# Column sums behind the product: VectorE starts on bank 0 alone, sums the squares of banks 0, 5, 6 and 7, and GpSimd adds those of banks 1 to 4

## The chip, the core and the metric

The kernel runs on one core of a Trainium2 chip. TensorE (PE) multiplies, VectorE (DVE), ScalarE (ACT) and GpSimd (POOL) work element by element, and SyncE (SP) issues the transfers. Each engine runs its own list of instructions in order and waits on semaphores for the others. The metric is the device time of one execution in microseconds.

## The reference

Four layers follow each other, each of the form x = x + conv(group_norm(x)) on an array of 128 x 128 positions and 32 channels, all in float32. Within a layer, every position is normalised over its 32 channels, projected to two operands with sigmoid gates (and, in three layers, a mask), and the two operands are multiplied channel by channel as 128 x 128 matrices. The product is then normalised over its 32 channels and projected out, and an output gate scales it:

```python
AT = jnp.einsum('bqrc,bkrc->bqkc', Q, K)   # 32 channels, each a 128x128x128 product
AT = _ln(AT, g_out, b_out)                 # mean and variance over the 32 channels of a position
return (AT @ wv1 + bv1) * V                # V is the output gate
```

What the change touches is the middle line: for each of the 128 x 128 positions the sum of the 32 products and the sum of their 32 squares. In the third layer (layer 2, counted from 0) the gate is applied before the last projection; in layer 1 the gate is computed from the product itself.

## The kernel before

Everything stays on the chip between the load of x and the store of the result. A partition is one of the 128 rows of the product; a tile of the product has 128 partitions and, along them, 128 positions times 32 channels. All work is issued from five lists written out by hand, one for each engine, in a loop over the four layers; semaphores alone order them, and no scheduler moves anything.

**The product, by banks.** The 32 channels are done in eight "banks" of four channels (`NB = 8`, `CB = 4`). PE writes bank b into PSUM bank `in_ps[:, b % 4]` with eight matmul instructions in the profile (L991). ACT then issues two instructions for it: a copy into the tile `product` (L448) and a square into one of four buffers, `sq2[:, b % SQ]` (L455, `SQ = 4`). Each of the two adds 1 to the semaphore `s_prodsb`. PE may write bank b + 4 when both have read bank b.

**The sums over channels.** The plain sums of banks 6 and 7 are made by PE (`PE_SUMS = 2`, L998, into `sum_ps`). Those of banks 0 to 5 are made by DVE in `sums(first, end, to)`, one reduction for the banks from `first` to `end - 1` (L717). The squares of the banks in `POOL_SQUARES` are added by POOL, one 128x512 addition for each bank after the first (L344), into two buffers `sq2_sum` that lie in the tile `sig`; one DVE reduction (L738) then sums the result over the channels. The squares of the other banks are summed by DVE in `squares(b, to)` (L721), which adds 1 to `s_part_sq`. The partial sums lie in `part` (SBUF) or `in_psum` (quarters of one PSUM bank) and are merged by `add` (L724). Since sq2 has four buffers, ACT must wait, before it squares bank 4 + k, until whoever reads the square of bank k has done so.

**Behind the sums**, on DVE: `n_mean` (L749) and `n_both` (L752) and the term of the last bank (L757) give the variance, then nine steps over two halves give the reciprocal root `rs2` (the steps from L526 to L540 in layers 0 and 3, from L768 to L783 in layers 1 and 2). In layer 2, DVE first gives out the mean (L747), and POOL subtracts it from the product (L358). Then `norm_product(t)` (L808) writes the normalised product z2, of which the first four or five tiles come at once; PE transposes them (L1035), ACT brings them back (L481; L477 in layer 2), PE projects (L1044; L1051 in layer 2), DVE adds the shift and multiplies by the gate (L837), and POOL adds to x (L367).

**Beside that**, PE fills the time behind the product with the output gates still missing (`project_gate`, L963; ACT's sigmoid is L404). In layer 1 it instead transposes the raw product back (L1016), and its gates are projected from that (L1021).

The list of DVE behind the product is:

```python
sums(0, 2, in_psum[0])
n = sums(2, 4, part[:, 0, 0])
squares(3, in_psum[2])
vector.wait_ge(dve, n)
add(in_psum[1], part[:, 0, 0], in_psum[0])
n = sums(4, NB - PE_SUMS, part[:, 0, 1])
squares(6, part[:, 1, 0])
...
n_pool = mark(vector.tensor_reduce(part[:, 1, 1], sq2_sum[:, len(POOL_SQUARES) % 2], AX.X, ALU.add))
```

Of the kernel before, what the change touches and what calls it, by code (L numbers as in the profile page):

```python
# [33 lines left out]
ALU = mybir.AluOpType  # L34
ACT = mybir.ActivationFunctionType
AX = mybir.AxisListType
# [13 lines left out]
NB = C * N // CH  # L50
CB = C // NB
LAYERS = 4
SQ = 4
POOL_SQUARES = (0, 1, 2, 4, 5)
PE_SUMS = 2
POOL_NORMS = (3, 0, 0, 3)
EARLY_GATES = 3
# [22 lines left out]
def build(nc, x_d, mask_d, const_d, w_in_d, w_out_d, vec_d, bias_d, out_d):  # L80
    with ExitStack() as ctx:
        def sb(name, shape, dt=F32):
            return ctx.enter_context(nc.sbuf_tensor(name, shape, dt))

        def sem(name):
            return ctx.enter_context(nc.semaphore(name))
# [42 lines left out]
        sq2 = sb("sq2", [P, SQ, N, CB])  # L129
        part = sb("part", [P, 2, 4, N])  # L130
        sums2 = sb("sums2", [P, 2, 2, N])
# [24 lines left out]
        sq2_sum = sig[:].rearrange("p h b o -> p h (b o)").rearrange("p h (i c) -> p h i c", c=CB)  # L156
# [23 lines left out]
        dve = sem("dve")  # L180
# [23 lines left out]
        s_part_sq = sem("s_part_sq")  # L204
        s_sq2 = sem("s_sq2")
# [23 lines left out]
        def chunk(a, t):  # L229
            return a[:, CH * t:CH * (t + 1)]  # L230
# [5 lines left out]
        def parts_bank(l):  # L236

            bank = ps[:, 0 if GATE_FROM_PRODUCT[l] else 3]
            return [bank[:, N * n:N * (n + 1)] for n in (1, 2, 3, 0)]
# [46 lines left out]
        def _(pool):  # L286
# [15 lines left out]
            def expand_operands(l):  # L302
                pool.tensor_tensor(w_operand[:, l], w_in[:, l, 0:2 * O].unsqueeze(1).broadcast_to([P, R, 2 * O]),
                                   own_in_pair.unsqueeze(2).broadcast_to([P, R, 2 * O]), ALU.mult).then_inc(s_wexp, 1)

            def expand_gates(l):
                by_group(w_gate[:, l], w_in[:, l, 2 * O:NW], C).then_inc(s_wgate, 1)
# [13 lines left out]
            for l in range(LAYERS):  # L321
                if MASKED[l]:
                    for n in range(2 * T):
                        if n in MASKED_BY_DVE:
                            continue
                        if l == 0 and 1 <= n < LAYERS:

                            expand_operands(n)
                            expand_gates(n)
                        pool.wait_ge(s_op, 2 * T * l + n + 1)  # L330
                        if n % 2 and n // 2 + 1 <= BURSTS:

                            pool.wait_ge(s_root, BURSTS * l + n // 2 + 1)
                        half = operands[:, :, IH * n:IH * (n + 1)]
                        m = mask[:, l, IH * n:IH * (n + 1)].unsqueeze(1).broadcast_to([P, O, IH])
                        pool.tensor_tensor(half, half, m, ALU.mult).then_inc(s_masked, 1)  # L336

                adds = len(POOL_SQUARES) - 1
                for n, b in enumerate(POOL_SQUARES[1:], 1):
                    pool.wait_ge(s_prodsb, 2 * (NB * l + b + 1))  # L340
                    if n >= 2:
                        pool.wait_ge(s_sq2, adds * l + n - 1)
                    now = sq2[:, 0] if n == 1 else sq2_sum[:, n % 2]
                    pool.tensor_tensor(sq2_sum[:, (n + 1) % 2], now, sq2[:, b % SQ], ALU.add).then_inc(s_sq2, 1)  # L344

                for t in range(T - POOL_NORMS[l], T):
                    if t == T - POOL_NORMS[l]:
                        pool.wait_ge(s_rs2_pool, sum(n > 0 for n in POOL_NORMS[:l + 1]))
                    i = slice(IC * t, IC * (t + 1))
                    pool.tensor_tensor(z2[:, i], product[:, i], rs2[:, i].unsqueeze(2).broadcast_to([P, IC, C]),  # L350
                                       ALU.mult).then_inc(s_z2_pool, 1)

                if GATE_FIRST[l]:
                    pool.wait_ge(s_mean, 1)
                    pool.wait_ge(s_prodsb, 2 * NB * (l + 1) - 1)
                    for t in range(T):
                        i = slice(IC * t, IC * (t + 1))
                        pool.tensor_tensor(product[:, i], product[:, i], mean[:, i].unsqueeze(2).broadcast_to([P, IC, C]),  # L358
                                           ALU.subtract).then_inc(s_centred, 1)
                if GATE_FROM_PRODUCT[l]:  # L360
                    for t in range(T - 1):
                        pool.wait_ge(s_prodT, t + 1)
                        pool.tensor_tensor(chunk(xT, t), chunk(xT, t), chunk(prodT, t), ALU.add).then_inc(s_xp, 1)
                    pool.wait_ge(s_xp, T - 1)
                for t in range(T - 1):
                    pool.wait_ge(s_y, T * l + t + 1)
                    pool.tensor_tensor(chunk(xT, t), chunk(xT, t), chunk(y, t), ALU.add).then_inc(s_xnew, 1)  # L367
# [3 lines left out]
        def _(act):  # L371
            act.wait_ge(s_set, 2)
            act.activation(warm[:], warm_in[:], ACT.Sigmoid)
            for l in range(LAYERS):
# [70 lines left out]
                for b in range(NB):  # L445
                    act.wait_ge(s_prod, NB * l + b + 1)
                    bank = in_ps[:, b % 4].rearrange("p (c i) -> p c i", c=CB)
                    act.activation(product[:, :, CB * b:CB * (b + 1)], bank.rearrange("p c i -> p i c"),  # L448
                                   ACT.Copy).then_inc(s_prodsb, 1)

                    if b in (4, 5, 6):
                        act.wait_ge(s_sq2, (len(POOL_SQUARES) - 1) * l + max(1, b - 4))
                    elif b == 7:
                        act.wait_ge(s_part_sq, 3 * l + 1)
                    act.activation(sq2[:, b % SQ], bank.rearrange("p c i -> p i c"), ACT.Square).then_inc(s_prodsb, 1)  # L455


# [53 lines left out]
        def _(vector):  # L511
            done = [0]

            def mark(ins):
                done[0] += 1
                ins.then_inc(dve, 1)
                return done[0]
# [57 lines left out]
            for l in range(LAYERS):  # L575
# [14 lines left out]
                n = mark(vector.tensor_scalar(guess.bitcast(I32), gvar[:].bitcast(I32), -0.5, GUESS, ALU.mult, ALU.add))  # L590
# [4 lines left out]
                n = mark(vector.scalar_tensor_tensor(step, term, -STEP_A, guess, ALU.add, ALU.mult))  # L595
                vector.wait_ge(dve, n)
                n = mark(vector.scalar_tensor_tensor(term, step, step, gvar_b[:], ALU.mult, ALU.mult))
# [115 lines left out]
                in_psum = parts_bank(l)  # L713

                def sums(first, end, to):
                    vector.wait_ge(s_prodsb, 2 * (NB * l + end) - 1)
                    return mark(vector.tensor_reduce(to, product[:, :, CB * first:CB * end], AX.X, ALU.add))  # L717

                def squares(b, to):
                    vector.wait_ge(s_prodsb, 2 * (NB * l + b + 1))  # L720
                    vector.tensor_reduce(to, sq2[:, b % SQ], AX.X, ALU.add).then_inc(s_part_sq, 1)  # L721

                def add(to, one, other):
                    return mark(vector.tensor_tensor(to, one, other, ALU.add))  # L724

                sums(0, 2, in_psum[0])
                n = sums(2, 4, part[:, 0, 0])
                squares(3, in_psum[2])
                vector.wait_ge(dve, n)
                add(in_psum[1], part[:, 0, 0], in_psum[0])  # L730
                n = sums(4, NB - PE_SUMS, part[:, 0, 1])
                squares(6, part[:, 1, 0])
                vector.wait_ge(dve, n)
                n_sum = add(sums2[:, 0, 1], part[:, 0, 1], in_psum[1])
                vector.wait_ge(s_part_sq, 3 * l + 2)
                n_sq = add(in_psum[2], part[:, 1, 0], in_psum[2])
                vector.wait_ge(s_sq2, (len(POOL_SQUARES) - 1) * (l + 1))
                n_pool = mark(vector.tensor_reduce(part[:, 1, 1], sq2_sum[:, len(POOL_SQUARES) % 2], AX.X, ALU.add))  # L738
                vector.wait_ge(dve, n_sum)
                vector.wait_ge(s_prod_sum, l + 1)  # L740
                total, total_sq = (sums2[:, n, 0] for n in range(2))
                n_total = add(total, sums2[:, 0, 1], sum_ps)
                vector.wait_ge(dve, n_pool)
                n_sq = add(total_sq, part[:, 1, 1], in_psum[2])
                vector.wait_ge(dve, n_total)
                if GATE_FIRST[l]:
                    vector.tensor_scalar(mean[:], total, 1.0 / C, None, ALU.mult).then_inc(s_mean, 1)  # L747
                now = in_psum[3] if ROOT_IN_PSUM[l] else var2[:]
# [3 lines left out]
                n_both = mark(vector.scalar_tensor_tensor(now, total_sq, 1.0 / C, now, ALU.mult, ALU.add))  # L752

                halves = slice(0, N // 2), slice(N // 2, N)
                vector.wait_ge(s_part_sq, 3 * (l + 1))
                vector.wait_ge(dve, n_both)
                last_step = [mark(vector.scalar_tensor_tensor(now[:, i], part[:, 1, 2, i], 1.0 / C, now[:, i], ALU.mult,  # L757
                                                              ALU.add)) for i in halves]
# [363 lines left out]
```

## Time and profile before

| what | value |
|---|---|
| median of 3 runs | 307.55 us (307.28 to 307.95) |
| time of the profiled execution | 308.12 us |
| its span, first to last instruction | 306.3 us |
| PE busy | 268.6 us (88%) |
| DVE busy | 242.7 us (79%) |
| ACT busy | 180.1 us (59%) |
| POOL busy | 139.7 us (46%) |
| L717 (plain sums) | 12 instructions of 1.22 to 1.23 us |
| chain that ended last, by engine | DVE 42%, PE 39%, ACT 8%, issue 4%, POOL 2%, DMA 2% |

The profiled execution lies 0.57 us above the median of the runs; 1.82 us of it are outside its span. The shares are averages over stages with different limits, so they say little about one place: behind each of the four products, the engine that ends last has to be read from that stage. "Issue" in the chain is time in which the engine waited for nothing that the profile shows.

### The profile page before, as it was taken

The numbers are of one execution on the slowest core, as the hardware profiler recorded it, in microseconds if no ns is written. First come the engines' busy times: TensorE is split into PE (matmuls) and PEld (weight loads), VectorE is DVE, ScalarE is ACT, GpSimd is POOL, SyncE is SP. The second block draws the span as 40 slices with busy tenths as digits, with TensorE's granted clock in tenths as the row PEclk, the third lists the DMA queues.
The fourth block names the chain that finished last, engine by engine and source line by source line (L and its number), as shares of the span: only waits on it lengthen the run. The fifth ranks groups of instructions, "written<-read, shape, count | busy, mean of one in ns | idle before, by whom it ended". The sixth has DMA issues, their size and how long they took to land.

```text
span 306.3 us, 4801 instructions
## 1 busy us (share of the span) xinstructions
PE 268.6 (88%) x1598; PEld 188.2 (61%) x1598; DVE 242.7 (79%) x732; ACT 180.1 (59%) x313; POOL 139.7 (46%) x125
## 2 busy tenths in 40 slices
PE   4789988999977997799998799799798989999894
PEld 2577765694526786595553678659352667759451
DVE  3747997689887999669588799966999599955964
ACT  1155855687316875396650687559593569669641
POOL 0221668264910367567492027756885000004385
PEclk9877999999999999999999999999999799999999
DMA  7500000000000000000000000000000000000015
GB/s 224 197 0 3 0 0 0 3 2 1 0 0 0 2 2 2 0 3 0 0 0 2 1 0 2 0 2 0 1 3 0 0 0 3 0 2 0 0 71 205
DMA packets 3050, 5.62 MB, mean 18 GB/s; under 512 B 466, under 2 KB 594, under 8 KB 3027
## 3 DMA queue, kind: packets, MB, share of 16 engines
q1 hardware_dynamic: 3026, 5.33, 5.1%
q8 instruction: 13, 0.21, 0.3%
q14 instruction: 11, 0.08, 0.1%
HBM read 3.23 MB, written 2.10 MB: 17 GB/s over the span
## 4 chain that ended last, share of the span: by engine, by line
DVE 42%; PE 39%; ACT 8%; issue 4%; POOL 2%; DMA 2%; SPq 1%; DVEq 0%
DVE operands L644 8%; PE ps L935 7%; DVE zp L637 6%; PE ps L991 5%; PE ps L1044 5%; DVE rs L616 5%; PE ps L911 5%; PE ps L963 3%; PE ps L1035 3%; DVE bn L817 3%; POOL xT L367 2%; DVE root L532 2%; ACT product L448 2%; PE ps L1021 2%; PE ps L919 2%
## 5 line engine op out<-in xcount | busy, mean ns | idle before, releaser
L336 POOL TENSOR_TENSOR operands<-operands,mask 128x512 f32<-128x512 f32 x42 | 53.5, 1288 | 67.2 <-DVE operands L644 46.5
L935 PE MATMUL ps<-w_operand,zT 64*128 64x256 f32 x512 | 66.2, 392 | 1.2 <-DVE operands L644 0.6
L935 PEld LDWEIGHTS ps<-w_operand,zT 64*128 64x128 f32 x512 | 49.1, 187 | 11.9 <-issue 9.5
L644 DVE TENSOR_TENSOR operands<-ps,sig 128x512 f32<-128x512 f32 x64 | 42.2, 683 | 9.1 <-ACT sig L399 8.9
L399 ACT ACTIVATE sig<-ps 128x512 f32<-128x512 f32 x64 | 38.1, 596 | 18.9 <-PE ps L935 18.9
L381 ACT ACTIVATE xg<-xT,gbias,gscale 128x512 f32<-128x512 f32 (+1 forms) x32 | 24.6, 780 | 34.4 <-DVE gbias L604 34.4
L911 PEld LDWEIGHTS ps<-const,xg 128*128 128x128 f32 x256 | 33.8, 207 | 11.2 <-issue 4.6
L911 PE MATMUL ps<-const,xg 128*128 128x128 f32 x256 | 38.4, 300 | 2.1 <-ACT xg L381 1.5
L367 POOL TENSOR_TENSOR xT<-xT,operands 128x512 f32<-128x512 f32 x28 | 35.8, 1287 | 3.9 <-DVE operands L837 2.6
L616 DVE TENSOR_REDUCE rs<-sq 128x16 f32<-128x512 f32 x32 | 21.8, 680 | 14.3 <-ACT sq L388 14.2
L919 PE MATMUL ps<-const,zp 128*128 128x128 f32 x128 | 21.1, 288 | 13.0 <-DVE zp L637 12.9
L991 PEld LDWEIGHTS ps<-operands 128*128 128x128 f32 x256 | 29.0, 192 | 5.7 <-issue 5.2
L991 PE MATMUL ps<-operands 128*128 128x128 f32 x256 | 29.5, 276 | 2.8 <-DVE operands L685 2.8
L392 ACT ACTIVATE zT<-ps,inv_c 128x512 f32<-128x512 f32 x32 | 21.9, 685 | 16.8 <-PE ps L919 16.8
L344 POOL TENSOR_TENSOR sig<-sq 128x512 f32<-128x512 f32 x4 | 5.1, 1274 | 57.0 <-ACT sq L455 57.0
L861 PE MATMUL ps<-xT 128*128 128x512 f32 x50 | 27.6, 687 | 3.8 <-DMA xT<-in_x 3.8
L919 PEld LDWEIGHTS ps<-const,zp 128*128 128x128 f32 x128 | 13.9, 143 | 22.0 <-DVE zp L637 20.2
L1035 PEld LDWEIGHTS ps<-const,operands 128*128 128x128 f32 x128 | 15.3, 141 | 18.3 <-issue 15.9
L837 DVE SCALAR_TENSOR_TENSOR operands<-ps,out_shift,gateT 128x512 f32<-128x512 f32 x24 | 18.0, 749 | 10.1 <-PE ps L1044 5.5
L388 ACT ACTIVATE sq<-ps 128x512 f32<-128x512 f32 x32 | 19.1, 596 | 10.8 <-PE ps L911 10.6
L1044 PE MATMUL ps<-zp,w_out 128*128 128x512 f32 x48 | 24.6, 605 | 0.7 <-ACT zp L481 0.7
L448 ACT ACTIVATE product<-ps 128x512 f32<-128x512 f32 x32 | 21.6, 674 | 5.7 <-PE ps L991 5.7
(118 smaller groups left out, 449.2 us busy)
## 6 DMA issues: line engine op xcount, KB each, us to landing
xT<-in_x SPq DMA_DIRECT2D x8, 256.0 KB, 5.2
out<-xT SPq DMA_DIRECT2D x8, 256.0 KB, 2.0
w_in_raw<-in_w_in SPq DMA_DIRECT2D x1, 320.0 KB, 5.4
w_out_raw<-in_w_out SPq DMA_DIRECT2D x1, 320.0 KB, 5.8
const<-in_const SPq DMA_DIRECT2D x1, 259.0 KB
mask<-in_mask SPq DMA_DIRECT2D x1, 192.0 KB, 5.5
vec<-in_vec SPq DMA_DIRECT2D x1, 10.5 KB
bias_row<-in_bias SPq DMA_DIRECT2D x1, 2.5 KB
```

What stands on the lines that cost most here:

```text
L336: pool.tensor_tensor(half, half, m, ALU.mult).then_inc(s_masked, 1)
L367: pool.tensor_tensor(chunk(xT, t), chunk(xT, t), chunk(y, t), ALU.add).then_inc(s_xnew, 1)
L399: act.activation(sig[:, h].rearrange("p b (o k) -> p b o k", k=G), half_of(h, 1), ACT.Sigmoid).then_inc(s_sig, 1)
L448: act.activation(product[:, :, CB * b:CB * (b + 1)], bank.rearrange("p c i -> p i c"), ACT.Copy).then_inc(s_prodsb, 1)
L616: vector.tensor_reduce(rs[:, p % 3], sq[:, p % 2], AX.X, ALU.add).then_inc(s_red, 1)
L644: vector.tensor_tensor(to, half_of(h, 0), sig[:, h].rearrange("p b (o g) -> p b o g", g=G), ALU.mult).then_inc(s_op, 1)
L861: pe.matmul(bank, xT[:, 0:P], chunk(xT, 0), start=True, stop=True)
L911: last = pe.matmul(pos_ps[:, p % 3, s], xg[:, p % 2, s], centre, start=True, stop=True)
L919: last = pe.transpose(zt_ps[:, N * b:N * (b + 1)], zp[:, p % 2, G * b:G * (b + 1)], ident)
L935: last = pe.matmul(to, z, w_operand[own, l], start=True, stop=True)
L991: last = pe.matmul(in_ps[:, b % 4, N * c:N * (c + 1)], operands[:, C + ch], operands[:, ch], start=True, stop=True)
L1044: pe.matmul(out_ps[:, t % 2], w_out[:, l].rearrange("p g c -> p (g c)"), z2T[:, t % 2], start=True, stop=True).then_inc(s_out, 1)
```

## The change

The first reduction of DVE takes bank 0 alone (`sums(0, 1)`) and the later ones banks 1 and 2, 3 and 4, and 5, so that there are four reductions of the product where there were three. DVE sums the squares of banks 0, 5, 6 and 7 (before: 3, 6 and 7); POOL adds those of banks 1 to 4, in three additions (before: 0, 1, 2, 4 and 5, in four). The merges get two more additions and another order, and ACT's waits for the four buffers follow the new readers.

```diff
@@ -51,7 +51,8 @@
 CB = C // NB
 LAYERS = 4
 SQ = 4
-POOL_SQUARES = (0, 1, 2, 4, 5)
+POOL_SQUARES = (1, 2, 3, 4)
+DVE_SQUARES = (0, 5, 6, 7)
 PE_SUMS = 2
 POOL_NORMS = (3, 0, 0, 3)
 EARLY_GATES = 3
@@ -340,7 +341,7 @@
                     pool.wait_ge(s_prodsb, 2 * (NB * l + b + 1))
                     if n >= 2:
                         pool.wait_ge(s_sq2, adds * l + n - 1)
-                    now = sq2[:, 0] if n == 1 else sq2_sum[:, n % 2]
+                    now = sq2[:, POOL_SQUARES[0] % SQ] if n == 1 else sq2_sum[:, n % 2]
                     pool.tensor_tensor(sq2_sum[:, (n + 1) % 2], now, sq2[:, b % SQ], ALU.add).then_inc(s_sq2, 1)
 
                 for t in range(T - POOL_NORMS[l], T):
@@ -448,10 +449,10 @@
                     act.activation(product[:, :, CB * b:CB * (b + 1)], bank.rearrange("p c i -> p i c"),
                                    ACT.Copy).then_inc(s_prodsb, 1)
 
-                    if b in (4, 5, 6):
-                        act.wait_ge(s_sq2, (len(POOL_SQUARES) - 1) * l + max(1, b - 4))
-                    elif b == 7:
-                        act.wait_ge(s_part_sq, 3 * l + 1)
+                    if b == 4:
+                        act.wait_ge(s_part_sq, len(DVE_SQUARES) * l + 1)
+                    elif b > 4:
+                        act.wait_ge(s_sq2, (len(POOL_SQUARES) - 1) * l + max(1, b - 5))
                     act.activation(sq2[:, b % SQ], bank.rearrange("p c i -> p i c"), ACT.Square).then_inc(s_prodsb, 1)
 
 
@@ -723,25 +724,33 @@
                 def add(to, one, other):
                     return mark(vector.tensor_tensor(to, one, other, ALU.add))
 
-                sums(0, 2, in_psum[0])
-                n = sums(2, 4, part[:, 0, 0])
-                squares(3, in_psum[2])
+                n_first = sums(0, 1, in_psum[0])
+                squares(0, in_psum[2])
+                n = sums(1, 3, part[:, 0, 0])
                 vector.wait_ge(dve, n)
-                add(in_psum[1], part[:, 0, 0], in_psum[0])
-                n = sums(4, NB - PE_SUMS, part[:, 0, 1])
-                squares(6, part[:, 1, 0])
+                n_first = add(in_psum[1], part[:, 0, 0], in_psum[0])
+                n = sums(3, 5, part[:, 0, 1])
+                n_last = sums(5, NB - PE_SUMS, part[:, 0, 2])
                 vector.wait_ge(dve, n)
-                n_sum = add(sums2[:, 0, 1], part[:, 0, 1], in_psum[1])
-                vector.wait_ge(s_part_sq, 3 * l + 2)
-                n_sq = add(in_psum[2], part[:, 1, 0], in_psum[2])
+                n_sum = add(in_psum[0], part[:, 0, 1], in_psum[1])
+                squares(5, part[:, 1, 0])
+                vector.wait_ge(dve, n_sum)
+                n_sum = add(sums2[:, 0, 1], part[:, 0, 2], in_psum[0])
+                vector.wait_ge(s_part_sq, len(DVE_SQUARES) * l + 2)
+                add(in_psum[2], part[:, 1, 0], in_psum[2])
+                squares(6, part[:, 1, 1])
                 vector.wait_ge(s_sq2, (len(POOL_SQUARES) - 1) * (l + 1))
-                n_pool = mark(vector.tensor_reduce(part[:, 1, 1], sq2_sum[:, len(POOL_SQUARES) % 2], AX.X, ALU.add))
+                n_pool = mark(vector.tensor_reduce(part[:, 1, 3], sq2_sum[:, len(POOL_SQUARES) % 2], AX.X, ALU.add))
+                vector.wait_ge(s_part_sq, len(DVE_SQUARES) * l + 3)
+                vector.wait_ge(dve, n_pool - 1)
+                n_sq = add(in_psum[2], part[:, 1, 1], in_psum[2])
                 vector.wait_ge(dve, n_sum)
                 vector.wait_ge(s_prod_sum, l + 1)
                 total, total_sq = (sums2[:, n, 0] for n in range(2))
                 n_total = add(total, sums2[:, 0, 1], sum_ps)
                 vector.wait_ge(dve, n_pool)
-                n_sq = add(total_sq, part[:, 1, 1], in_psum[2])
+                vector.wait_ge(dve, n_sq)
+                n_sq = add(total_sq, part[:, 1, 3], in_psum[2])
                 vector.wait_ge(dve, n_total)
                 if GATE_FIRST[l]:
                     vector.tensor_scalar(mean[:], total, 1.0 / C, None, ALU.mult).then_inc(s_mean, 1)
@@ -752,7 +761,7 @@
                 n_both = mark(vector.scalar_tensor_tensor(now, total_sq, 1.0 / C, now, ALU.mult, ALU.add))
 
                 halves = slice(0, N // 2), slice(N // 2, N)
-                vector.wait_ge(s_part_sq, 3 * (l + 1))
+                vector.wait_ge(s_part_sq, len(DVE_SQUARES) * (l + 1))
                 vector.wait_ge(dve, n_both)
                 last_step = [mark(vector.scalar_tensor_tensor(now[:, i], part[:, 1, 2, i], 1.0 / C, now[:, i], ALU.mult,
                                                               ALU.add)) for i in halves]
```

DVE's list in layer 0, from the first reduction behind the product to the merge that completes the plain sum; ps is a PSUM target, part and sums2 are in SBUF, sq2 holds the squares, sig what POOL added. Before:

```order
L717 TENSOR_REDUCE ps<-product 128x128 [waits s_prodsb]
L717 TENSOR_REDUCE part<-product 128x128 [waits s_prodsb]
L721 TENSOR_REDUCE ps<-sq2 128x128 [waits s_prodsb]
L724 TENSOR_TENSOR ps<-part,ps 128x128 [waits dve]
L717 TENSOR_REDUCE part<-product 128x128 [waits s_prodsb]
L721 TENSOR_REDUCE part<-sq2 128x128 [waits s_prodsb]
L724 TENSOR_TENSOR sums2<-part,ps 128x128 [waits dve]
L724 TENSOR_TENSOR ps<-part,ps 128x128 [waits s_part_sq]
L738 TENSOR_REDUCE part<-sig 128x128 [waits s_sq2]
L724 TENSOR_TENSOR sums2<-sums2,ps 128x128 [waits s_prod_sum,dve]
```

With the change (line numbers are one to five higher there):

```order
L718 TENSOR_REDUCE ps<-product 128x128 [waits s_prodsb]
L722 TENSOR_REDUCE ps<-sq2 128x128 [waits s_prodsb]
L718 TENSOR_REDUCE part<-product 128x128 [waits s_prodsb]
L725 TENSOR_TENSOR ps<-part,ps 128x128 [waits dve]
L718 TENSOR_REDUCE part<-product 128x128 [waits s_prodsb] x2
L725 TENSOR_TENSOR ps<-part,ps 128x128 [waits dve]
L722 TENSOR_REDUCE part<-sq2 128x128 [waits s_prodsb]
L725 TENSOR_TENSOR sums2<-part,ps 128x128 [waits dve]
L725 TENSOR_TENSOR ps<-part,ps 128x128 [waits s_part_sq]
L722 TENSOR_REDUCE part<-sq2 128x128 [waits s_prodsb]
L743 TENSOR_REDUCE part<-sig 128x128 [waits s_sq2]
L725 TENSOR_TENSOR ps<-part,ps 128x128 [waits dve,s_part_sq]
```

Before, the third row reads the square of bank 3 and the sixth that of bank 6; with the change the second row reads bank 0's, and those of banks 5 and 6 both stand behind the last reduction of the product. Behind DVE's last reduction of the product (the fifth row before; the second of the "x2" row with the change) four rows stood up to and with POOL's sum (L738); now there are six up to that (L743), and a further merge follows it.

ACT's list in layer 0, the copies and squares of banks 4 to 7. Before:

```order
L448 ACTIVATE product<-ps 128x128x4 [waits s_prod]
L455 ACTIVATE sq2<-ps 128x512 [waits s_sq2]
L448 ACTIVATE product<-ps 128x128x4 [waits s_prod]
L455 ACTIVATE sq2<-ps 128x512 [waits s_sq2]
L448 ACTIVATE product<-ps 128x128x4 [waits s_prod]
L455 ACTIVATE sq2<-ps 128x512 [waits s_sq2]
L448 ACTIVATE product<-ps 128x128x4 [waits s_prod]
L455 ACTIVATE sq2<-ps 128x512 [waits s_part_sq]
```

With the change:

```order
L449 ACTIVATE product<-ps 128x128x4 [waits s_prod]
L456 ACTIVATE sq2<-ps 128x512 [waits s_part_sq]
L449 ACTIVATE product<-ps 128x128x4 [waits s_prod]
L456 ACTIVATE sq2<-ps 128x512 [waits s_sq2]
L449 ACTIVATE product<-ps 128x128x4 [waits s_prod]
L456 ACTIVATE sq2<-ps 128x512 [waits s_sq2]
L449 ACTIVATE product<-ps 128x128x4 [waits s_prod]
L456 ACTIVATE sq2<-ps 128x512 [waits s_sq2]
```

The instructions keep their places. The square of bank 4 now waits for a reduction of DVE (`s_part_sq`) where it waited for POOL, and that of bank 7 for POOL (`s_sq2`) where it waited for DVE.

## Rows read from the trace of the kernel before

**Rows 1.** Chain that ended last, whole span: start us, us, what.

```profile
...
220.32 0.69 DVE operands L808
221.14 2.36 PE ps L1035 x16
...
290.05 0.60 DVE operands L808
290.79 0.64 PE ps L1035 x4
...
```

**Rows 2.** Timeline of ACT behind layer 3's product: start us, us, instruction, [idle before].

```profile
277.03 0.60 ACT L448 ACTIVATE product<-ps 128x512 f32<-128x512 f32 x1 [0.29 <-PE ps L991]
...
278.95 0.63 ACT L448 ACTIVATE product<-ps 128x512 f32<-128x512 f32 x1
...
280.86 0.69 ACT L448 ACTIVATE product<-ps 128x512 f32<-128x512 f32 x1
...
281.81 0.71 ACT L448 ACTIVATE product<-ps 128x512 f32<-128x512 f32 x1
...
284.20 0.78 ACT L455 ACTIVATE sq<-ps 128x512 f32<-128x512 f32 x1
```

**Rows 3.** Timeline of DVE there, up to `n_both` (L752).

```profile
278.64 1.23 DVE L717 TENSOR_REDUCE ps<-product 128x128 f32<-128x1024 f32 x1 [3.08 <-ACT product L448]
280.60 1.22 DVE L717 TENSOR_REDUCE part<-product 128x128 f32<-128x1024 f32 x1 [0.73 <-ACT product L448]
281.74 0.68 DVE L721 TENSOR_REDUCE ps<-sq 128x128 f32<-128x512 f32 x1
...
284.03 0.69 DVE L721 TENSOR_REDUCE part<-sq 128x128 f32<-128x512 f32 x1 [0.25 <-ACT sq L455]
284.63 0.28 DVE L724 TENSOR_TENSOR sums<-part,ps 128x128 f32<-128x128 f32 x1
...
285.62 0.28 DVE L724 TENSOR_TENSOR sums<-sums,ps 128x128 f32<-128x128 f32 x1
...
286.22 0.68 DVE L721 TENSOR_REDUCE part<-sq 128x128 f32<-128x512 f32 x1
286.81 0.28 DVE L752 SCALAR_TENSOR_TENSOR var<-sums,var 128x128 f32<-128x128 f32 x1
```

**Rows 4.** Timeline of POOL there: the first two of its four additions.

```profile
279.18 1.28 POOL L344 TENSOR_TENSOR sig<-sq 128x512 f32<-128x512 f32 x1 [44.96 <-ACT sq L455]
280.60 1.28 POOL L344 TENSOR_TENSOR sig<-sig,sq 128x512 f32<-128x512 f32 x1
```

**Rows 5.** Timeline of all engines where layer 0 starts its normalised tiles.

```profile
72.25 3.07 DVE L808 TENSOR_TENSOR operands<-product,ps 128x512 f32<-128x512 f32 x5
...
73.08 1.17 PE L1035 MATMUL ps<-const,operands 128*128 128x128 f32 x8
...
73.76 1.11 ACT L481 ACTIVATE zp<-ps 128x512 f32<-128x512 f32 x2
```

**Rows 6.** Timeline of all engines at the same place of layer 1.

```profile
143.02 2.47 DVE L808 TENSOR_TENSOR operands<-product,ps 128x512 f32<-128x512 f32 x4
...
144.75 0.49 PE L1035 MATMUL ps<-const,operands 128*128 128x128 f32 x3
```

**Rows 7.** Timeline of PE at the start of layer 1, then of layer 3.

```profile
89.41 1.96 PE L861 MATMUL ps<-xT 128*128 128x512 f32 x4
91.67 2.05 PE L911 MATMUL ps<-const,xg 128*128 128x128 f32 x16 [0.30 <-DVE xg L607]
...
237.55 3.00 PE L861 MATMUL ps<-xT 128*128 128x512 f32 x4
240.34 2.62 PE L911 MATMUL ps<-const,xg 128*128 128x128 f32 x16
```

**Rows 8.** Busy time by stretch: us, PE, PEld, DVE, ACT, POOL (instructions), PEclk (granted clock).

```profile
...
217.00:220.00 3.00, 2.38 (x6) 0.76 (x4) 2.90 (x22) 2.22 (x4) 3.00 (x4) 1.00 0.01 3
...
238.00:242.00 4.00, 4.00 (x13) 2.47 (x12) 1.54 (x11) 1.30 (x2) 0.00 (x0) 0.57 0.00 0
```

## The prediction, made before the changed kernel had run

> **What bounds the kernel now.** I read the chain that ended last first, since the busy shares mix stages. The reader sees there that the tiles normalised by DVE (L808) hand over to PE's transposition (L1035) in layers 2 and 3, with nothing between them [rows 1]. So in these two layers whatever DVE does behind the product sets when the rest of the layer starts. Layer 0 and layer 1 don't show L808 on the chain; there I read the place itself below.
>
> Then I read ACT, DVE and POOL apart behind one product, and took layer 3's, since it ends on the chain. ACT runs without a gap: a copy and a square for each bank, the copies of banks 0, 2, 4 and 5 at 277.03, 278.95, 280.86 and 281.81, so 0.95 a bank, and the square of bank 7 at 284.20 [rows 2]. DVE has gaps there: 3.08 us before its first reduction, which waits for the copy of bank 1, 0.73 before the second, 0.25 before the square of bank 6 at 284.03 [rows 3]. From 284.03 on it has none. The rest of its work is 2.78 us up to L752 at 286.81. So ACT, up to the square of bank 6, and then DVE's own work set the end; POOL's sum is ready before DVE asks for it.
>
> **Prices.** A reduction of 128x1024 takes 1.14 from its start to the next instruction's (280.60 to 281.74), one of 128x512 takes 0.60 and 0.59 (284.03 to 284.63, 286.22 to 286.81), and three small ones with no reduction among them 0.60 together (285.62 to 286.22) [rows 3]. From 284.03 to 286.81 there are three reductions of 512 and five small instructions; with 0.593 a reduction this leaves 1.00 for the five, so 0.20 each.
>
> A reduction of 512 over the product (four channels of one bank, not eight of two) doesn't occur before. Its bounds are 0.59, the price of the same number of elements of squares, and 1.14, as if the price hung on the 128 results alone. I take 0.59: the price of 1024 is that of 512 plus 0.55, so it grows with the elements read.
>
> **The change part by part, on layer 3's clock.** ACT's times don't move: its instructions keep their places, and its new waits are met early (below).
>
> *The early part of DVE's list.* The copy of bank 0 ends at 277.63 [rows 2]. The reduction of bank 0 starts about 277.67, the one of its squares 0.59 later, and DVE is free at 278.86. Banks 1 and 2 wait for the copy of bank 2, over at 279.58: start 279.62, end about 280.85. The merge behind it waits for that very instruction, so it can't start before its end, and is over by about 281.2. All this lies in gaps, and costs nothing as long as it is done when the copy of bank 4 ends at 281.55; some 0.3 us of that cover are left.
>
> *The late part.* From 281.59 on DVE no longer waits for anybody. Up to L752's successor there are: one reduction of 1024 (banks 3 and 4), 1.14; five of 512 (bank 5, the squares of 5 and 6, POOL's sum, the squares of 7), 5 x 0.593 = 2.96; and seven small ones (two merges of plain sums, two of squares, the two totals, L749's successor), 7 x 0.20 = 1.40. The sum is 5.50, so L752's successor (`n_both`, L761 with the change) starts at 281.59 + 5.50 = 287.09 instead of 286.81: **about 0.28 us later**. The inputs are there in time: the square of bank 5 comes 1.91 ahead of that of bank 7 [rows 2], thus at 282.29, and DVE reaches it at 283.5; bank 6's is over at about 284.0, and DVE reaches it at 284.5. The waits that the merges carry are for instructions at least two places back on DVE, which end 0.05 us or more before their turn.
>
> Said otherwise: the last wait moves forward from bank 6's square to bank 4's copy, which gives 284.03 - 281.59 = 2.44 us, and 5.50 us of work stand behind it instead of 2.78, so 2.72 more.
>
> *POOL.* Three additions instead of four. The first needs the square of bank 2, not bank 1, so it starts 0.95 later than 279.18, at 280.13; the pitch is 1.42 [rows 4], so they start at 280.13, 281.55 and 282.97 and end at 284.25, while DVE asks for the sum at about 285.1. The removed addition is worth nothing: POOL had no other work waiting.
>
> *ACT's waits.* The square of bank 4 (281.3) now needs DVE's reduction of bank 0's squares, over at 278.95. That of bank 7 (284.20) needs POOL's second addition, over at 282.83. Cover 2.4 and 1.4 us, so nothing; behind a late square would stand the next copy, and PE's next bank.
>
> *What a late L752 makes late.* All the root's steps and L808 follow on DVE without a gap. In layer 2 the mean (L747) is late by the same amount, POOL's subtraction with it, then L808 and PE [rows 1]: 0.28 lost. Layer 3: 0.28 lost. Layer 0: the first tile of L808 at 72.25 is done at about 72.93 (five take 3.07, so 0.60 apart with a tail of some 0.08), and PE starts the transposition at 73.08 [rows 5]; its four take 0.64 [rows 1], until 73.72, and ACT, which had been at the output gates without a gap, takes the tile at 73.76. So DVE was late there by as much as the gates, and at most 0.04 is covered: 0.24 lost. Layer 1: the first tile is done at 143.70, and PE comes to it at 144.75 because of the raw product [rows 6]; 0.9 us of cover, nothing lost.
>
> Sum: 0.28 + 0.28 + 0.24 = 0.80. The profiled execution took 308.12 us (span 306.3), so it would take 308.9; it lies 0.57 above the median of the runs, 307.55, and from that the forecast is **308.35 us**.
>
> What can be told from no change in a measurement of this kernel is about 0.2%, 0.6 us; the forecast is 0.26%, little above it.
>
> **The page that speaks for the split, and the row.** DVE's gaps of 3.08 and 0.73 us come from waiting for two banks at a time [rows 3]. On this the Trainium skill, Perfetto Trace Analysis, section Optimizing Scalar/DVE Operations, says that where Vector isn't saturated but holds up other engines, breaking up instructions may let work complete sooner; the same section says that grouping into larger operations helps where the engine is saturated. Behind bank 4's copy the trace has DVE saturated, so by the trace the second half decides.
>
> **Rivals.**
>
> *Sooner, not later (6 in 100).* The early start pays: DVE then ends behind ACT's last square. That square ends at 284.98 [rows 2]; its reduction would start at 285.02 instead of 286.22, so each stage could gain up to 1.20. It decides at 5.22 us of work behind bank 4's copy (286.81 - 281.59); I count 5.50. If the seven small instructions cost 0.10 each, the work would be 4.80, and each of the three stages 0.42 earlier: 306.3 us. Against it: 0.20 is what three of them in a row show. The skill's page named above would have it this way.
>
> *Lost in the covers (22 in 100).* One or two of the three stages don't pass the delay on, layer 0's above all, where gates and tiles come within 0.04 us of each other, or the small ones cost 0.17: 0 to 0.5 us in all, 307.6 to 308.1.
>
> *The clock (18 in 100).* PE's granted clock falls at the start of layer 3: 0.57 in the stretch from 238 to 242, mostly at 1.2 GHz [rows 8]; at the start of layer 1, with the same instructions, it stays at 2.4 GHz. From the first L861 to the end of 16 of L911 it is 5.41 against 4.31 us [rows 7], so a fall costs 1.1 us. The delay of the stages moves what PE does against whatever decides this. If another fall comes, 309.45 (10 in 100); if this one goes, 307.25 (8 in 100). PE's idle stretch before L1035 grows by 0.28 in layers 2 and 3; before, in layer 2, the clock held at 1.00 there [rows 8]. The Trainium skill, TensorE: Matmul & The Clock Gate, section What's actually happening, says that the gate's observation runs freely and isn't started by the kernel, and calls the outcome run-variable. That the trace has one start of a layer with the fall and one without it agrees.
>
> *The product's reduction of 512 costs 1.14 (4 in 100).* Then 0.55 more on each of three stages: 310.0 us.
>
> **Chances and range.** The forecast's own case, three stages late, has 50 in 100, between 308.0 and 308.7. With the lost covers and the added fall of the clock it is 82 in 100: **307.5 to 309.45**. Faster by over 0.2% (below 306.9): the first rival and a little of the clock, 0.07. Within 0.2% (306.9 to 308.2): the lost covers, the vanished fall, and the lower edge of the forecast's own case, 0.36. Slower: the rest, 0.57.
>
> **What the changed profile would show.** DVE's first reduction behind each product starts about 1 us earlier against ACT's first copy; DVE has its last wait before the reduction of banks 3 and 4, and from there no gap; L752's successor lies 10.06 us behind ACT's first copy, where it lay 9.78 (286.81 - 277.03). POOL has three additions and ends before DVE asks. PE's first L1035 is 0.24 to 0.28 later against the product in layers 0, 2 and 3, and not in layer 1. Wrong would be the forecast if ACT has a gap before a square, if the reduction of bank 5 takes well over 0.6, or if the delay is there but doesn't reach L1035.

## The result, and the profile after

| | before | changed |
|---|---|---|
| median of 14 runs each | 307.50 us (305.83 to 309.26) | 308.72 us (307.94 to 312.19) |
| ratio, 95% interval | | 1.0064 (1.0037 to 1.0092) |
| profiled execution, its span | 308.12, 306.3 us | 308.64, 306.8 us |

The change makes the kernel slower, by 1.97 us by the ratio (0.0064 x 307.5), where 0.8 us (0.26%) was forecast. By the medians it is 1.22 us, and 308.72 lies within the range of the forecast, but the interval of the ratio leaves 0.26% out. The ratios here and below leave out runs more than 1.5% above the fastest of their kernel, in the experiment before_late_23 five of its 12, all at a mean granted clock of 0.970 or less, so that the text goes by all runs there.

The profile after, behind layer 3's product. DVE first (start us, us, instruction, [idle before]):

```profile
277.67 0.69 DVE L718 TENSOR_REDUCE ps<-product 128x128 f32<-128x512 f32 x1 [2.10 <-ACT product L449]
278.27 0.68 DVE L722 TENSOR_REDUCE ps<-sq 128x128 f32<-128x512 f32 x1
279.62 1.22 DVE L718 TENSOR_REDUCE part<-product 128x128 f32<-128x1024 f32 x1 [0.67 <-ACT product L449]
280.88 0.29 DVE L725 TENSOR_TENSOR ps<-part,ps 128x128 f32<-128x128 f32 x1
281.58 1.81 DVE L718 TENSOR_REDUCE part<-product 128x128 f32<-128x1024 f32 x2 [0.41 <-ACT product L449]
283.31 0.28 DVE L725 TENSOR_TENSOR ps<-part,ps 128x128 f32<-128x128 f32 x1
283.50 0.68 DVE L722 TENSOR_REDUCE part<-sq 128x128 f32<-128x512 f32 x1
...
285.09 0.68 DVE L743 TENSOR_REDUCE part<-sig 128x128 f32<-128x512 f32 x1
...
286.48 0.68 DVE L722 TENSOR_REDUCE part<-sq 128x128 f32<-128x512 f32 x1
287.07 0.28 DVE L761 SCALAR_TENSOR_TENSOR var<-sums,var 128x128 f32<-128x128 f32 x1
```

ACT's first copies behind the four products, and POOL's additions in layer 3:

```profile
59.17 0.60 ACT L449 ACTIVATE product<-ps 128x512 f32<-128x512 f32 x1 [1.17 <-PE ps L1000]
129.73 0.60 ACT L449 ACTIVATE product<-ps 128x512 f32<-128x512 f32 x1 [3.07 <-PE ps L1000]
206.89 0.60 ACT L449 ACTIVATE product<-ps 128x512 f32<-128x512 f32 x1 [1.18 <-PE ps L1000]
277.03 0.60 ACT L449 ACTIVATE product<-ps 128x512 f32<-128x512 f32 x1 [0.29 <-PE ps L1000]
```

```profile
280.16 1.27 POOL L345 TENSOR_TENSOR sig<-sq 128x512 f32<-128x512 f32 x1 [44.84 <-ACT sq L456]
281.57 2.69 POOL L345 TENSOR_TENSOR sig<-sig,sq 128x512 f32<-128x512 f32 x2
```

The reader sees DVE's last wait ahead of the reduction of banks 3 and 4 (281.58), as against the square of bank 6 in [rows 3], and no gap after it. L761 starts at 287.07, which is 10.04 us behind ACT's first copy, where L752 stood 9.78 behind it.

The same first copies in layers 0 to 2 of the kernel before; that of layer 3 stands in [rows 2]:

```profile
59.32 0.60 ACT L448 ACTIVATE product<-ps 128x512 f32<-128x512 f32 x1 [1.19 <-PE ps L991]
129.92 0.60 ACT L448 ACTIVATE product<-ps 128x512 f32<-128x512 f32 x1 [3.05 <-PE ps L991]
207.09 0.60 ACT L448 ACTIVATE product<-ps 128x512 f32<-128x512 f32 x1 [1.18 <-PE ps L991]
```

PE's transpositions (L1044, L1035 before) in layers 0, 2 and 3 of the changed kernel:

```profile
73.19 1.17 PE L1044 MATMUL ps<-const,operands 128*128 128x128 f32 x8
221.21 3.36 PE L1044 MATMUL ps<-const,operands 128*128 128x128 f32 x16 [2.02 <-DVE operands L817]
291.05 1.16 PE L1044 MATMUL ps<-const,operands 128*128 128x128 f32 x8 [1.72 <-DVE operands L817]
```

The first start lies 14.02 us behind ACT's first copy in layer 0 and in layer 3, where it lay 13.76, and 14.32 in layer 2 where it lay 14.05. So the delay reaches PE, 0.26, 0.27 and 0.26 us. But in layer 2 sixteen transpositions take 3.36 us where they took 2.36 [rows 1]. The busy time by stretch (us, PE, PEld, DVE, ACT, POOL, PEclk, DMA share, GB/s) says why:

```profile
218.00:220.00 2.00, 1.19 (x3) 0.19 (x1) 2.00 (x17) 1.30 (x3) 2.00 (x3) 1.00 0.00 0
220.00:222.00 2.00, 0.79 (x5) 0.71 (x6) 2.00 (x7) 0.00 (x0) 2.00 (x3) 0.88 0.00 0
222.00:224.00 2.00, 2.00 (x12) 2.00 (x11) 1.96 (x4) 1.74 (x3) 2.00 (x3) 0.50 0.00 0
224.00:226.00 2.00, 2.00 (x10) 1.33 (x9) 1.56 (x4) 1.54 (x3) 0.52 (x1) 0.76 0.00 0
```

PE's granted clock falls to 1.2 GHz (0.50) just as the transpositions begin. This execution hides it in the span: the fall that the kernel before had at the start of layer 3 [rows 7, 8], 1.1 us, isn't there, so that the span grew by only 0.5 us.

Over the 14 runs, time goes with the mean granted clock: at 0.971 to 0.978 they take 307.9 to 309.2 us, at 0.968 and 0.969 309.8 to 310.3, at 0.963 311.7 and 312.2.

Layer 0's delay doesn't last. From its first copy to that of layer 1 it is 70.60 us before and 70.56 with the change: the 0.24 us are still there at the start of layer 1, and then one instruction of DVE in layer 1's input part is shorter. Before, and with the change:

```profile
111.54 0.62 DVE L532 SCALAR_TENSOR_TENSOR root<-root 128x16 f32<-128x16 f32 x1
```

```profile
111.66 0.29 DVE L533 SCALAR_TENSOR_TENSOR root<-root 128x16 f32<-128x16 f32 x1
```

It takes 0.59 to 0.62 us in all eight profiled executions (here and below) with the old division of the squares between DVE and POOL, and 0.28 to 0.31 in all six with the new one. At the other end, from the start of DVE's last addition to the end of the span, the changed kernel takes about 0.2 us more (3.7 against 3.5) in each of its five profiled executions. No run shows why either happens.

### The profile page after: what moved, and what is told of

It is laid out like the page before. It is cut to its first block, busy times and chain, and to the rows that moved or that the text cites. A ratio compares the mean times of both kernels' runs of the same rounds, so it can differ in the third digit from the quotient of the medians.

```text
span 306.8 us, 4817 instructions
## 1 busy us (share of the span) xinstructions
PE 268.3 (87%) x1598; PEld 188.7 (62%) x1598; DVE 247.4 (81%) x748; ACT 180.3 (59%) x313; POOL 134.5 (44%) x121
## 4 chain that ended last, share of the span: by engine, by line
DVE 44%; PE 39%; ACT 6%; issue 4%; POOL 2%; DMA 2%; SPq 1%; DVEq 0%
DVE operands L645 8%; PE ps L944 7%; DVE zp L638 6%; PE ps L1000 5%; PE ps L1053 5%; DVE rs L617 5%; PE ps L920 5%; PE ps L1044 4%; PE ps L972 3%; DVE bn L826 3%; POOL xT L368 2%; DVE root L533 2%; PE ps L1030 2%; PE ps L928 2%; DVE operands L846 2%
## 5 line engine op out<-in xcount | busy, mean ns | idle before, releaser
L870 PE MATMUL ps<-xT 128*128 128x512 f32 x50 | 26.7, 667 | 3.8 <-DMA xT<-in_x 3.8
L1044 PEld LDWEIGHTS ps<-const,operands 128*128 128x128 f32 x128 | 16.5, 149 | 18.8 <-issue 18.0
L1053 PE MATMUL ps<-zp,w_out 128*128 128x512 f32 x48 | 24.6, 605 | 0.7 <-ACT zp L482 0.7
```

Source lines behind the costliest of these rows:

```text
L870: pe.matmul(bank, xT[:, 0:P], chunk(xT, 0), start=True, stop=True)
L1044: last = pe.transpose(normed_bank(l, t)[:, N * b:N * (b + 1)], z2[:, i0:i0 + G], ident)
L1053: pe.matmul(out_ps[:, t % 2], w_out[:, l].rearrange("p g c -> p (g c)"), z2T[:, t % 2], start=True, stop=True).then_inc(s_out, 1)
```

## The experiments

My theory after the result: (1) the delay of 0.8 us is real, and (2) the longer idle stretch that it gives PE ahead of the transpositions of layers 2 and 3 makes the clock fall there more often, at about 1 us each. Rivals: the set of runs had bad luck with the clock; or the other order of work on DVE and POOL costs something that one profile doesn't show.

What all runs gave ("low" is the number of runs whose mean granted clock was at most 0.975):

| kernel | ratio (interval) | median, us | low |
|---|---|---|---|
| before, beside the experiments, three sets | | 307.53 | 36 of 105 |
| before_again | 0.9975 (0.9927 to 1.0023) | 306.80 | 2 of 12 |
| changed, first set | 1.0064 (1.0037 to 1.0092) | 308.72 | 11 of 14 |
| after_again | 1.0073 (1.0033 to 1.0114) | 309.66 | 9 of 12 |
| before_late | 1.0076 (1.0038 to 1.0114) | 309.29 | 10 of 12 |
| before_late_23 | 1.0009 (0.9965 to 1.0053) | 309.12 | 8 of 12 |
| before_late_01 | 1.0012 (0.9976 to 1.0047) | 307.60 | 2 of 12 |
| after_warm | 1.0008 (0.9977 to 1.0040) | 307.33 | 0 of 12 |
| after_warm_again | 1.0020 (0.9986 to 1.0054) | 307.73 | 2 of 12 |
| before_warm | 0.9974 (0.9941 to 1.0008) | 306.02 | 1 of 12 |
| before_warm_more | 0.9958 (0.9923 to 0.9993) | 306.18 | 0 of 12 |
| after_warm_more | 0.9988 (0.9956 to 1.0020) | 306.09 | 0 of 12 |
| split_only | 0.9978 (0.9942 to 1.0014) | 307.18 | 1 of 10 |
| squares_only | 1.0047 (1.0012 to 1.0083) | 308.43 | 4 of 10 |

**Both kernels again, without an edit.**

> The kernel before, once more, so that each of its runs is listed with its granted clock. Every theory expects a ratio of 1.000 with an interval of about 0.3% to either side. If the clock falls of TensorE are what scatters the runs, time and mean granted clock go together here as in the changed kernel's runs (307.9 to 308.6 us at 0.974 to 0.978, 309.8 to 312.2 us at 0.963 to 0.969); if not, the runs scatter at one clock.

> The changed kernel, once more. If the excess over the 0.8 us of lateness (1.97 us were measured by the ratio) is a real part of the change: ratio 1.005 to 1.008 again. If it was the luck of the clock in one set of runs: 1.0026, the lateness alone.

The slowdown repeats at 1.0073, so luck in one set is out. In before_again, too, time goes with the clock: 309.3 and 309.4 us at 0.970 and 0.969, 305.4 to 306.2 at 0.983, 303.7 at 0.986 and 0.989. In the profile of after_again both places fall:

```profile
220.00:222.00 2.00, 2.00 (x11) 2.00 (x11) 2.00 (x4) 1.75 (x3) 2.00 (x3) 0.50 0.00 0
...
290.00:292.00 2.00, 1.47 (x9) 1.14 (x10) 2.00 (x5) 0.95 (x2) 2.00 (x3) 0.92 0.00 0
292.00:294.00 2.00, 2.00 (x5) 0.86 (x5) 0.74 (x3) 0.18 (x1) 0.65 (x1) 0.50 0.00 0
294.00:296.00 2.00, 2.00 (x9) 1.29 (x9) 0.75 (x2) 0.60 (x1) 1.26 (x1) 0.73 0.00 0
```

In layer 3 the fall begins a little behind the first transpositions; the projection L1053 takes 2.08 us here and 1.12 in the first execution of the change, which has no fall there:

```profile
290.38 1.16 PE L1044 MATMUL ps<-const,operands 128*128 128x128 f32 x8 [1.71 <-DVE operands L817]
291.70 2.08 PE L1053 MATMUL ps<-zp,w_out 128*128 128x512 f32 x2 [0.15 <-ACT zp L482]
```

From there (290.38) to the end of the span (307.8) it is 17.42 us, where that first execution took 15.75 (291.05 to 306.8). So this fall cost 1.67 us.

At one clock the runs lie near the forecast: those at 0.983 take 305.95 us before (mean of the 36 beside the experiments with 0.982 to 0.984) and 306.84 with the change (two runs only), 0.9 us more.

**The delay alone**, in all layers; and then in layers 2 and 3, and in 0 and 1.

```diff
+                if l in range(LAYERS):        # (2, 3) and (0, 1) in the other two
+                    vector.tensor_tensor(spare[:], const[:, 0:208], const[:, 0:208], ALU.add)
                 vector.wait_ge(dve, n_total)
```

> The kernel before with one spare VectorE addition of 208 elements (about 0.28 us) ahead of the variance in each layer: the same lateness as the change, and nothing else of it. Lateness, with the falls of the clock that it may bring: the same ratio as the changed kernel, 1.005 to 1.008 if that repeats, L808 later by 0.28 us in all layers. Lateness alone: 1.0026. If the excess comes from VectorE's and GpSimd's other order of work: 1.0026 here and 1.006 for the changed kernel.

> The kernel before with the spare addition of 0.28 us in layers 2 and 3 only, where TensorE idles ahead of the transpositions. If the falls of the clock come from that idle stretch: 1.005 to 1.007, nearly all of the excess, with falls behind 220 and 290 us in the trace. If any lateness anywhere brings falls: 1.003 to 1.005, and as much in layers 0 and 1. Lateness alone: 1.0018.

> The kernel before with the spare addition in layers 0 and 1 only, where TensorE is at work until the transpositions. If the falls come from the idle stretch of layers 2 and 3: 1.0008 (0.24 us in layer 0, none in layer 1), no falls at the transpositions of layers 2 and 3 beyond those of the kernel before. If any lateness brings them: 1.003 to 1.005.

The timeline of DVE in before_late shows the addition, 0.29 us from its start to the next:

```profile
286.53 0.37 DVE L747 TENSOR_TENSOR spare<-const 128x208 f32<-128x208 f32 x1
286.82 0.28 DVE L752 SCALAR_TENSOR_TENSOR var<-sums 128x128 f32<-128x128 f32 x1
```

With nothing else of the change it is as slow as the change, 1.0076, and the clock falls at both places:

```profile
222.00:224.00 2.00, 2.00 (x11) 2.00 (x10) 1.67 (x4) 1.04 (x2) 2.00 (x3) 0.50 0.00 0
...
294.00:296.00 2.00, 2.00 (x7) 1.19 (x6) 0.75 (x1) 0.60 (x1) 0.56 (x1) 0.50 0.00 0
```

So the slowdown doesn't need the other order of work on DVE and POOL. In before_late_23 the clock falls in layer 3 of the profiled execution (first fence); in before_late_01 at neither place (second):

```profile
222.00:224.00 2.00, 2.00 (x12) 1.11 (x10) 2.00 (x5) 2.00 (x4) 1.90 (x2) 1.00 0.00 0
...
292.00:294.00 2.00, 2.00 (x4) 0.86 (x5) 0.77 (x2) 0.32 (x1) 0.78 (x1) 0.50 0.00 0
```

```profile
222.00:224.00 2.00, 2.00 (x16) 1.34 (x13) 2.00 (x5) 1.72 (x3) 2.00 (x3) 1.00 0.00 0
...
292.00:294.00 2.00, 1.85 (x11) 1.08 (x10) 1.68 (x4) 1.05 (x2) 1.51 (x2) 1.00 0.03 8
```

The ratio of before_late_23 says 1.0009, against what was expected. Over all its runs its median is 309.12 beside 307.77 of the kernel before on that chip, 1.35 us more, while before_late_01 has 307.60. So by the medians and by the clocks the excess comes with the delay in layers 2 and 3; the ratio alone wouldn't show it.

**TensorE's idle stretch filled** in layers 2 and 3 with idle products, matmuls whose results nobody reads, in the changed kernel (twice) and in the kernel before.

```diff
+WARM_BEFORE_NORMED = (0, 0, 2, 1)
                 pe.wait_ge(s_prodsb, 2 * NB * (l + 1))
+                keep_warm(WARM_BEFORE_NORMED[l], in_ps[:, 0])
```

> The changed kernel with TensorE's idle stretch behind the gates filled by idle products (two in layer 2, one in layer 3), so that the clock can't fall between the gates and the transpositions. If the excess is falls at that place: 1.000 to 1.003, and the granted clock stays at 1.00 from 216 to 232 us. If the falls at other places make the excess, or something else does: 1.005 to 1.008 as without the filling.

> The kernel before with the same filling of TensorE's idle stretch (two idle products in layer 2, one in layer 3). If the clock falls at that place now and then before the change too: 0.997 to 0.999. If it falls there only with the later sums: 1.000. Either way the changed kernel with the filling should stand 0.8 us (0.26%) above it, the lateness alone, if lateness and falls of the clock are all there is; if something else of the change costs, clearly more than that, 1.2 us and above.

> The changed kernel with the filling, beside the kernel before with the filling on one chip. Lateness alone behind the filling: 0.26% above that one, 1.000 to 1.002 against the kernel before. Another cost of the change: 0.4% and more above that one.

PE in layer 2 of after_warm: four passes of two idle products, and transpositions at full clock, 2.45 us for sixteen:

```profile
218.06 1.88 PE L871 MATMUL ps<-xT 128*128 128x512 f32 x4
220.15 2.45 PE L1046 MATMUL ps<-const,operands 128*128 128x128 f32 x16 [0.21 <-DVE operands L818]
```

Against the kernel before without filling, the excess is gone: 1.0008 and 1.0020, and 2 of 24 low runs where there were 20 of 26. But the filling speeds the kernel before as well (0.9974), so filled has to be compared with filled. What is left then is 1.6 us by the means of 12 runs (307.76 against 306.16), more than the 0.8 expected and beyond the 1.2 that was to speak for another cost; with the runs of each some 4 us apart it doesn't decide. The traces of the next pair do better.

**More filling, at the starts of the layers too.**

```diff
+WARM_BEFORE_NORM_COLUMNS = (0, CH, 0, CH // 2)
                 keep_warm(WARM_BEFORE_NORM[l], pos_ps[:, 0])
+                keep_warm_part(WARM_BEFORE_NORM_COLUMNS[l], pos_ps[:, 0])
...
+                keep_warm_part(N if l else 0, pos_ps[:, 0])
                 pe.wait_ge(s_gdev, l + 1)
```

> The kernel before with the filling in layers 2 and 3 and, at the starts of the layers, with more idle products: a whole one more ahead of the first mean in layer 1, half a one in layer 3, a quarter between the two means in layers 1 to 3. If falls of the clock at the layers' starts are what is left of the scatter: 0.993 to 0.996 against the kernel before, and runs closer together than 2 us. If those starts fall whatever is done: 0.997, as with the first filling alone.

> The changed kernel with the same filling at all these places. Lateness and falls of the clock are the whole story: 0.8 us (0.26%) above the kernel before with that filling, at the same granted clock. If the change costs something besides: 0.5% and more above it.

Here the changed kernel stands 0.4 us above the other by the means (306.30 against 305.87), 0.3% by the ratios. In the profiled executions of this pair the granted clock is 1.00 from 57 to 298 us and from 58.7 to 300, nearly to the end of PE's work. From ACT's first copy in layer 0 (57.20 before, 58.76 with the change) to the end of the span (303.1, 305.3) the changed kernel takes 0.6 us more: nothing in layers 0 and 1, 0.26 in layer 2, and 0.5 in layer 3 with its end. So in these two executions the change costs 0.6 us without falls, and nothing else near 1 us. before_warm_more beats both kernels, 0.9958; its runs still lie 3.6 us apart where less than 2 was expected, so not all the scatter came from these falls.

**The change by halves.** split_only takes the new plain sums with the old squares, squares_only the new squares with the old plain sums.

```diff
 split_only:
+                sums(0, 1, in_psum[0])
+                n = sums(1, 3, part[:, 0, 0])
...
+                squares(3, in_psum[2])
+                n = sums(3, 5, part[:, 0, 1])
+                sums(5, NB - PE_SUMS, part[:, 0, 2])
```

> Of the change the plain sums alone: bank 0, then 1 and 2, 3 and 4, and 5, with their merges; the squares stay with VectorE (3, 6, 7) and GpSimd (0, 1, 2, 4, 5). VectorE then still waits for the square of bank 6, so n_both stands 9.78 us behind ACT's first copy as before: 1.000. If the split itself makes the sums late: 10.0 us, and 1.003 to 1.007.

> Of the change the squares alone: VectorE sums 0, 5, 6 and 7, GpSimd 1 to 4; the plain sums stay in pairs. One more reduction and one more merge behind bank 5's copy: n_both 10.24 us behind ACT's first copy, later than with the whole change (10.04), and 1.005 to 1.010. If the squares cost nothing and the split is to blame: 9.8 us, 1.000.

DVE in layer 3 of split_only, then ACT's first copy there:

```profile
283.07 0.69 DVE L721 TENSOR_REDUCE part<-sq 128x128 f32<-128x512 f32 x1 [0.33 <-ACT sq L455]
...
285.85 0.28 DVE L755 SCALAR_TENSOR_TENSOR var<-sums,var 128x128 f32<-128x128 f32 x1
```

```profile
276.07 0.60 ACT L448 ACTIVATE product<-ps 128x512 f32<-128x512 f32 x1 [0.29 <-PE ps L994]
```

And the same of squares_only:

```profile
280.40 1.22 DVE L718 TENSOR_REDUCE part<-product 128x128 f32<-128x1024 f32 x1 [0.41 <-ACT product L449]
...
285.10 0.28 DVE L758 SCALAR_TENSOR_TENSOR var<-sums,var 128x128 f32<-128x128 f32 x1
```

```profile
274.87 0.60 ACT L449 ACTIVATE product<-ps 128x512 f32<-128x512 f32 x1 [0.29 <-PE ps L997]
```

split_only: 9.78 us, as before, with a wait of 0.33 left for bank 6's square; so the split costs nothing and gains nothing. squares_only: 10.23 us. The squares cost 0.45 us, and the split, once the last wait has gone, gives back 0.19 of it (10.23 to 10.04). The ratio of squares_only, 1.0047, lies just under the 1.005 expected, and it has the longest idle stretch (2.21 us in layer 2) but only 4 low runs of 10, where the change has 20 of 26. Against the theory, then, a longer stretch hasn't brought more low runs; but "low" is a rough count. It takes in falls anywhere, and the profiled execution of squares_only, at 0.980, has the fall at layer 3's transpositions and lacks the one at the start of layer 3.

## Why the prediction was wrong

**Right:** the last wait and its place (281.59 forecast, 281.58); the price of the new reduction of 512 over the product, since it and the one of 1024 take 1.73 together (281.58 to 283.31); the work behind that wait, 10.04 us to L761 behind ACT's first copy (10.06); POOL's start (280.13, 280.16); ACT without a gap; the first transposition late by 0.26, 0.27 and 0.26 us in layers 0, 2 and 3, and by nothing in layer 1 (144.55 - 129.73 = 14.82 us, before 14.83). The sum of the delays as they reach PE, with what the gates cover in layer 0, is 0.77 us against 0.80.

**Wrong:** the step on the clock. The prediction said that "before, in layer 2, the clock held at 1.00 there" [rows 8], took an added fall for a matter of 10 in 100, and tied it to the delay's moving PE's work about, not to the longer idle stretch itself. It had seen that stretch grow by 0.28 us. Its price of a fall, 1.1 us, is right for layer 2 (1.00 on the sixteen transpositions) and too low for layer 3 (1.67). Of the profiled executions, those with 1.76 and 1.46 us of PE idle ahead of the transpositions (the kernel before twice, split_only, before_late_01) have none in 8 places; those with 2.0 to 2.2 and 1.7 to 1.9 us (the change twice, before_late, before_late_23, squares_only) have falls in 7 of 10; the five with the stretch filled have none in 10. The change's excess over its 0.77 us of delay, 1.2 us by the ratio, is put down to these falls: with the delay alone it is there, and with the stretch filled the falls go. Against it stand the low-clock runs of squares_only. The size fits as an estimate from few executions: in the five with the delay in layers 2 and 3, three falls of 1.00 and four of 1.67 us make 1.9 us for each, and three of the five lack the fall at the start of layer 3, of 1.1 us, which all four others without filling have (0.7 less for each). So falls were added at the transpositions and in part taken away before them, 1.3 us on balance. By that the added fall should have been in the likeliest case, near 309.45.

**Right in the sum, by luck:** two terms behind the transposition. Layer 0 was to lose 0.24 us and lost nothing by layer 1's product, as one DVE instruction there is 0.3 us shorter; layer 3 was to lose 0.28 and loses about 0.5, of which 0.2 come behind the last addition. The prediction had neither, and they nearly cancel: about 0.6 us without falls, against 0.80.

The Trainium skill, TensorE: Matmul & The Clock Gate, section What's actually happening, calls the default throttled and says that activity releases it; the runs agree in that the filled stretches keep 2.4 GHz in all 10 places. That section also calls the outcome run-variable, and of the two profiled executions of the change layer 3 falls in one and not in the other.

Of the other rivals, DVE didn't end sooner, and the product's reduction wasn't dearer. The covers took only 0.02 of layer 0's 0.26 us, yet that layer's delay was lost later, as said. The fall at the start of layer 3 did go in the profiled execution, which was the rival of 8 in 100, but together with an added one.

**Left open:** which executions fall at a given idle stretch and which don't; how much of the excess, 1.2 us by the ratio and 0.45 by the medians, is falls at the transpositions alone; and what makes DVE's instruction in layer 1 shorter and the end of the span longer.

## What to carry to other kernels

A delay on an engine that TensorE waits for is priced twice: the delay, and the chance that the longer wait drops TensorE's clock for the work behind it; here the second was the larger part by the ratio. So ahead of a stretch in which TensorE idles already, ask for the price of a fall, and fill the stretch with idle products before judging a change of 0.3% there. And an earlier start in a chain is worth only what it takes out from behind the last wait: the split by itself moved nothing, and the squares put behind that wait cost 0.45 us. Last, a sum that comes out near the measured one can hold terms that cancel: compare stage by stage, between executions with the same clock.

## What the runs showed of the hardware

A quarter of a microsecond more of idle time ahead of the transpositions went with 20 low-clock runs of 26 with the change, and 18 of 24 with the delay alone in layers 2 and 3, against 36 of 105 without. A kernel whose code doesn't change spreads over 5.4 us on one chip (305.16 to 310.54 us, 35 runs), with the mean granted clock from 0.964 to 0.983, so a change of under 0.5% is told here by the clock of each run as much as by its time. Much of that spread lies ahead of anything the change touches: in the two profiled executions of the kernel before, at 0.978 and 0.989, ACT's first copy in layer 0 starts at 59.32 and at 54.90 us, and from there to the end of the span both take 247.0.
